# VectorE's SBUF-only instructions as scalar_tensor_tensor, half of the attention's products on GpSimd, new instruction orders

**Profiler page.** The page is one execution under the profiler, slowest core; times in us unless marked ns, Lnnn a source line. Parts: engine busy times, 40 slices in busy tenths (PEclk is TensorE's granted clock), DMA queues, the critical chain, the costliest instruction groups (busy, mean ns, idle before and its releaser), DMA issues.

```text
span 1028.1 us, 6967 instructions; the slowest of 8 cores (1014.8 to 1028.1 us)
## 1 busy us (share of the span) xinstructions
PE 746.8 (73%) x2396; PEld 427.6 (42%) x2396; DVE 739.4 (72%) x937; ACT 561.3 (55%) x468; POOL 284.7 (28%) x114
## 2 busy tenths in 40 slices
PE   4778987799999897415899999986234447431777
PEld 2356664345666645203456566443100122110545
DVE  4469996758889687796456576599988878875732
ACT  2667660466354341101056885934989779999301
POOL 0237773022334230420221210222315314150000
PEclk9669999878888978856688888899565659875989
DMA  8000000202221000055012217000170070000000
GB/s 263 9 1 1 0 1 0 83 0 62 66 76 43 1 0 0 1 107 118 2 60 64 63 54 87 1 0 1 67 76 1 1 82 0 1 0 0 21 1 20
DMA packets 18291, 36.82 MB, mean 36 GB/s; under 512 B 2104, under 2 KB 12864, under 8 KB 17872
## 3 DMA queue, kind: packets, MB, share of 16 engines
q1 hardware_dynamic: 18256, 36.38, 15.7%
HBM read 32.17 MB, written 4.19 MB: 35 GB/s over the span
## 4 chain that ended last, share of the span: by engine, by line
PE 25%; DVE 15%; ACT 11%; issue 2%; POOL 0%; DVEq 0%
PE pb L1389 6%; PE pb L1377 6%; DVE score L885 3%; DVE n_c L892 3%; PE pb L1405 2%; DVE score L879 2%; ACT score L1144 2%; ACT aux L1128 2%; PE pb L1474 2%; PE pb L1415 2%; ACT aux L1134 2%; ACT score L1149 2%; PE pa L1463 2%; ACT score L1139 1%; PE pb L1493 1%
## 5 line engine op out<-in xcount | busy, mean ns | idle before, releaser
L1207 POOL TENSOR_TENSOR aux<-score 128x2048 f32<-128x2048 f32 x32 | 116.0, 3630 | 306.3 <-DVE score L879 306.3
L1377 PE MATMUL pb<-mt,w 128*128 128x512 f32 x256 | 134.7, 678 | 0.1
L1389 PE MATMUL pb<-w,h 128*128 128x256 f32 x512 | 130.1, 415 | 0.0
L98 ACT ACT_TABLE_LOAD x61 | 78.3, 1283 | 76.3 <-PEq L429 74.5
L1389 PEld LDWEIGHTS pb<-w,h 128*128 128x128 f32 x512 | 107.8, 211 | 25.3 <-issue 8.1
L879 DVE TENSOR_SCALAR score<-pa 128x512 f32<-128x512 f32 x128 | 84.2, 684 | 41.1 <-PE pa L1463 32.1
L1474 PE MATMUL pb<-score,v_n 128*32 128x512 f32 x256 | 40.7, 794 | 77.3 <-DVE v_n L905 77.3
L1463 PE MATMUL pa<-q_stack,k_stack 128*128 128x512 bf16 x128 | 55.7, 462 | 53.6 <-DVE score L879 51.3
L885 DVE TENSOR_TENSOR score<-score,aux 128x2048 f32<-128x2048 f32 x32 | 74.5, 2365 | 13.8 <-ACT aux L1134 13.8
L1377 PEld LDWEIGHTS pb<-mt,w 128*128 128x128 f32 x256 | 55.2, 217 | 67.3 <-issue 64.0
L1274 PE MATMUL pb<-h 128*128 128x256 f32 x256 | 66.4, 411 | 13.7 <-DVE state L644 10.1
(11 more groups left out here) (191 smaller groups left out, 1303.0 us busy)
## 6 DMA issues: line engine op xcount, KB each, us to landing
w<-in_w SPq DMA_DIRECT2D x32, 512.0 KB, 3.6
q_stack<-qk_parts SPq DMA_DIRECT2D x32, 128.0 KB, 8.4
k_stack<-qk_parts SPq DMA_DIRECT2D x32, 128.0 KB, 9.1
qk_parts<-w_in_xa SPq DMA_DIRECT2D x1, 1536.0 KB, 5.1
qk_parts<-w SPq DMA_DIRECT2D x1, 1536.0 KB, 5.1
w_in_xa<-in_x SPq DMA_DIRECT2D x2, 512.0 KB, 4.3
w_in_xa<-in_w_in SPq DMA_DIRECT2D x1, 1024.0 KB, 7.7
out<-x_res SPq DMA_DIRECT2D x2, 512.0 KB, 3.0
```

The lines of the kernel that those rows point to most:

```text
L98: self.act.preload_act_table_set(name)
L1207: pool.tensor_tensor(att["aux"][:, h % HG], s, s, ALU.mult).then_inc(cos_squared, 1)
L1377: last = pe.matmul(bank, w_1[:, e % 2, k, f * P:(f + 1) * P], mt[:, k], start=k == 0, stop=k == KD - 1)
L1389: last = pe.matmul(pd[:, j // 2, (j % 2) * D:(j % 2 + 1) * D], h1[:, e % 2, f, j * P:(j + 1) * P], w_2[:, e % 2, f, :], start=f == 0, stop ...
```

**Old kernel.**

| | before |
|---|---|
| time, median of 3 runs (us) | 1034.75 (1034.32 to 1036.32) |
| profiled execution, time (us) | 1029.91 |
| profiled execution, span of the slowest core (us) | 1028.1 |
| TensorE busy | 746.8 us, 73% |
| VectorE busy | 739.4 us, 72% |
| ScalarE busy | 561.3 us, 55% |
| GpSimd busy | 284.7 us, 28% |

**Reference program.**

```python
q = _l2norm(to_heads(q))
k = _l2norm(to_heads(k))
v = to_heads(v)
cos = jnp.einsum('bhsd,bhtd->bhst', q, k)
g_dist = jnp.arccos(jnp.clip(cos, -1.0 + EPS, 1.0 - EPS)) * SPHERE_RADIUS
attn_score = (1.0 + g_dist / BANDWIDTH ** 0.5) ** (-D_INTRINSIC - ALPHA)
n_r = jnp.sum(attn_score, axis=-1)
n_c = jnp.sum(attn_score, axis=-2)
k_tilde = (n_r ** (-A))[..., :, None] * attn_score * (n_c ** (-A))[..., None, :]
probs = k_tilde / jnp.maximum(jnp.sum(k_tilde, axis=-1, keepdims=True), 1e-12)
out = jnp.einsum('bhst,bhtd->bhsd', probs, v)
```

**Modification.** Many VectorE instructions that read and write SBUF alone become `scalar_tensor_tensor`: products as (a * 1.0) * b, copies and a cast as max of a tile with itself, maxima with a constant as the same maximum twice, the normalization of `layer_apply` with the factor as a broadcast tensor. The products of even heads go to GpSimd, which runs them in its order of squares and products; those of odd heads stay on VectorE, and their one semaphore becomes two. `val` is kept by heads instead of by tokens. The orders of the second and the last block are made anew on all engines (in the diff only those of ScalarE and GpSimd in the last block).

```diff
     act.activation(rstd, rstd, ACT.Exp, scale=-0.5).then_inc(rstd_ready, 1)
 
 
+def pair_op(dve, out, a, b, op):
+    return dve.scalar_tensor_tensor(out=out, in0=a, scalar=1.0, in1=b, op0=ALU.mult, op1=op)
+
+
 def layer_apply(dve, out, x, mv, rstd):
 
     for j in range(J):
-        last = dve.tensor_scalar(out[:, j, :], x[:, j, :], mv[:, j, 0:1], rstd[:, j:j + 1],
-                                 ALU.subtract, ALU.mult)
+        last = dve.scalar_tensor_tensor(out=out[:, j, :], in0=x[:, j, :], scalar=mv[:, j, 0:1],
+                                        in1=rstd[:, j:j + 1].to_broadcast([P, D]), op0=ALU.subtract, op1=ALU.mult)
     return last
 
 
...
     "third": {
...
-        "act": ("x5 a4 x2 w2 x1 w4 a1 x1 a2 x1 a1 x1 w1 x2 w2 x1 w1 x3 w1 x2 a1 w1 a1 x1 a2 w1 x1 w3 a1 w2 a3 w6 a4 "
-               "w5 a1 w1 x1 a2 x1 a1 w1 x2 w4 x2 a1 x1 w1 a3 x1 w5 a1 w1 a3 w6 x8 "),
-        "pool": ("a12 x4 a20 "),
+        "act": ("x6 a4 x1 w3 x1 w2 x1 w1 a1 x1 a2 x1 a1 x4 w1 x1 w1 x2 w1 x1 w3 a2 x1 a2 w2 x1 w3 a1 w1 a3 w6 a4 w5 "
+               "x4 a1 w1 x1 a3 w4 x1 w1 a1 w1 x1 a3 x1 w5 a1 w1 a3 w6 x8 "),
+        "pool": ("a23 x4 a41 "),
...
-        val = sb("val", [NB, J, D])
+        val = sb("val", [NB, H, J, DH])
...
-        ratio_ready = sem("ratio_ready")
+        ratio_pool = sem("ratio_pool"); ratio_dve = sem("ratio_dve")
...
-                        chb.step(dve.tensor_tensor(r_p[:], r_p[:], r_m[:].unsqueeze(2).to_broadcast([P, J, E]), ALU.mult))
+                        chb.step(pair_op(dve, r_p[:], r_p[:], r_m[:].unsqueeze(2).to_broadcast([P, J, E]), ALU.mult))
...
-                        dve.tensor_tensor(r_w[:], r_w[:], r_m[:].unsqueeze(2).to_broadcast([P, J, E]), ALU.mult).then_inc(rw_ready, 1)
+                        pair_op(dve, r_w[:], r_w[:], r_m[:].unsqueeze(2).to_broadcast([P, J, E]), ALU.mult).then_inc(rw_ready, 1)
...
-                        dve.tensor_tensor(val[:, w.seq, j], w.bank[:, 1, 0:D], b_qkv[:, 2 * D:], ALU.add).then_inc(qkv_taken, 1)
+                        dve.tensor_tensor(val[:, w.seq, :, j], w.bank[:, 1, 0:D].rearrange("p (h d) -> p h d", d=DH),
+                                          b_qkv[:, 2 * D:].rearrange("p (h d) -> p h d", d=DH), ALU.add).then_inc(qkv_taken, 1)
...
-                        dve.tensor_scalar(ss[:], ss[:], 1e-24, None, ALU.max).then_inc(ss_ready, 1)
+                        dve.scalar_tensor_tensor(out=ss[:], in0=ss[:], scalar=1e-24, in1=ss[:], op0=ALU.max, op1=ALU.max).then_inc(ss_ready, 1)
 
                     def t_norm():
                         w = qkv
                         dve.wait_ge(rn_ready, 1)
                         q4 = w.qk.rearrange("p j (h d) -> p (j h) d", d=DH)
-                        dve.tensor_tensor(q4, q4, ss[:].rearrange("p j h -> p (j h)").unsqueeze(2).to_broadcast([P, J * 2 * H, DH]),
+                        pair_op(dve, q4, q4, ss[:].rearrange("p j h -> p (j h)").unsqueeze(2).to_broadcast([P, J * 2 * H, DH]),
...
-                        chq.step(dve.tensor_copy(part(1), w.rest))
+                        chq.step(pair_op(dve, part(1), w.rest, w.rest, ALU.max))
...
                     def t_ratio(h):
-                        s = att["score"][:, h // HG % 2, h % HG]
-                        dve.wait_ge(part_ready, h // 2 + 1)
-                        dve.tensor_tensor(s, s, att["aux"][:, h % HG], ALU.mult).then_inc(ratio_ready, 1)
+                        if h % 2:
+                            s = att["score"][:, h // HG % 2, h % HG]
+                            dve.wait_ge(part_ready, h // 2 + 1)
+                            pair_op(dve, s, s, att["aux"][:, h % HG], ALU.mult).then_inc(ratio_dve, 1)
 
...
 
                         h = (g % NG) * HG + 2 * hf
-                        n_c, v_n = att["n_c"][:, 2 * hf:2 * hf + 2], att["v_n"]
+                        n_c = att["n_c"][:, 2 * hf:2 * hf + 2].rearrange("p h j -> p (h j)")
+                        v_n = att["v_n"][:, 2 * hf:2 * hf + 2].rearrange("p h j w -> p (h j) w")
                         cht.sync()
                         cht.step(dve.reciprocal(n_c, n_c))
                         if hf == 0 and g >= 1:
                             dve.wait_ge(pv_mm, g)
-                        cht.inc(dve.tensor_tensor(v_n[:, 2 * hf:2 * hf + 2, :, 0:DH],
-                                                  val[:, g // NG, :, h * DH:(h + 2) * DH].rearrange("p j (h d) -> p h j d", d=DH),
-                                                  n_c.unsqueeze(3).to_broadcast([P, 2, J, DH]), ALU.mult))
-                        dve.tensor_copy(v_n[:, 2 * hf:2 * hf + 2, :, DH:DH + 1], n_c.unsqueeze(3)).then_inc(v_ready, 1)
+                        cht.inc(pair_op(dve, v_n[:, :, 0:DH], val[:, g // NG, h:h + 2].rearrange("p h j d -> p (h j) d"),
+                                        n_c.unsqueeze(2).to_broadcast([P, 2 * J, DH]), ALU.mult))
+                        pair_op(dve, v_n[:, :, DH], n_c, n_c, ALU.max).then_inc(v_ready, 1)
 
                     def t_o_turn(g):
...
-                        cht.step(dve.tensor_scalar(d_m[:], d_m[:], 1e-12, None, ALU.max))
+                        cht.step(dve.scalar_tensor_tensor(out=d_m[:], in0=d_m[:], scalar=1e-12, in1=d_m[:], op0=ALU.max, op1=ALU.max))
                         cht.step(dve.reciprocal(d_m[:], d_m[:]))
-                        cht.step(dve.tensor_tensor(d_m[:], d_m[:], d_n[:], ALU.mult))
+                        cht.step(pair_op(dve, d_m[:], d_m[:], d_n[:], ALU.mult))
...
                         xs = x_res[:, s]
-                        cho.inc(dve.tensor_tensor(xs, xs, b_out[:].unsqueeze(1).to_broadcast([P, J, D]), ALU.add))
+                        cho.inc(pair_op(dve, xs, xs, b_out[:].unsqueeze(1).to_broadcast([P, J, D]), ALU.add))
 
...
                         tables.use(ATAN)
-                        act.wait_ge(ratio_ready, g * HG + 2 * hf + 2)
+                        act.wait_ge(ratio_pool, 2 * g + hf + 1)
+                        act.wait_ge(ratio_dve, 2 * g + hf + 1)
                         act.activation(pair(g, hf), pair(g, hf), ACT.Arctan).then_inc(atan_done, 1)
...
 
-                            pool.wait_ge(ratio_ready, h - HG + 1)
+                            pool.wait_ge(ratio_dve if h % 2 else ratio_pool, (h - HG) // 2 + 1)
                         pool.tensor_tensor(att["aux"][:, h % HG], s, s, ALU.mult).then_inc(cos_squared, 1)
 
-                    run("pool", name, streams, skip=skip, weigh=weigh, p_weigh=p_weigh, t_qkv=t_qkv, t_square=t_square)
+                    def t_ratio(h):
+                        if h % 2 == 0:
+                            s = att["score"][:, h // HG % 2, h % HG]
+                            pool.wait_ge(part_ready, h // 2 + 1)
+                            pool.tensor_tensor(s, s, att["aux"][:, h % HG], ALU.mult).then_inc(ratio_pool, 1)
+
+                    run("pool", name, streams, skip=skip, weigh=weigh, p_weigh=p_weigh, t_qkv=t_qkv, t_square=t_square, t_ratio=t_ratio)
 
...
```

More of the change, by code:

```diff
@@ L156 @@
     "second": {
[7 rows of a table removed]
+        "pe": ("l7 x1 l1 x1 l2 x2 l1 x2 l1 x1 l1 x3 l1 x2 l1 x4 l1 x5 l1 x1 l2 x1 l1 x5 l1 x3 l1 x2 l1 x2 l1 x3 l1 "
+               "x2 l1 x5 l1 x3 l1 x2 l1 x4 l1 x1 l1 x4 l1 x2 l1 x3 l1 x4 l2 x8 l1 x3 l1 x7 l1 x1 l1 x2 l1 x1 l1 x2 "
+               "l2 "),
+        "dve": ("l4 x1 l2 x1 l2 x3 l1 x2 l1 x2 l5 x1 l1 x2 l1 x3 l2 x2 l1 x1 l3 x3 l1 x2 l1 x1 l1 x2 l1 x1 l1 x1 l1 "
+               "x1 l2 x1 l1 x7 l1 x1 l1 x2 l1 x1 l1 x2 l1 x1 l1 x1 l2 x3 l2 x3 l2 x2 l1 x7 l1 x1 l2 x1 l2 x4 l1 x3 "
+               "l1 x8 l1 x4 l1 x7 l8 "),
+        "act": ("l1 x1 l6 x1 l3 x1 l6 x1 l2 x1 l2 x2 l1 x1 l3 x1 l2 x1 l1 x1 l1 x5 l1 x3 l1 x1 l1 x1 "),
+        "pool": ("l13 x1 l1 x3 l3 "),
     },
     "third": {
[13 rows of a table removed]
[13 rows of a table added]
     },
```

**Forecast.** VectorE, then ScalarE, was taken to bound the last block's attention. Of some 45 us leaving VectorE, 15 to 22 us counted on the path; the lower end plus about 2 us for parallel products gave 17 us: 1018 us, range 1001 to 1036.

**After the run.** New time over old: 1.011, so slower.

The kernel became slower: 1046.49 us median (1045.25 to 1047.64) against 1035.36 us (1034.32 to 1036.32) in the same session, a ratio of 1.011 with a 95% interval of 1.0093 to 1.0126. The profiled executions lie further apart than the medians: 1047.64 us (span 1045.8) against 1029.91 us (span 1028.1).

What follows compares the result with a forecast made beforehand.

Steps and rivals of the forecast that it cites:

- The place that bounds the kernel: Last block's attention: VectorE busy 47.81 of 50 us from 700 to 750 us, then ScalarE 48 from 850 to 950 us.
- The price of a product on GpSimd: Last block's attention: 16 products at about 3630 ns each, estimated by squares of the same shape, 58 us more on GpSimd.
- One on each engine at once (3.6 us): Ahead of each arctangent, two products in series on VectorE (4.7 us) become one each on VectorE and GpSimd, 3.6 us.
- The fall of the maximum on 16 elements to 174 ns: Last block: as scalar_tensor_tensor it no longer waits for GpSimd, falling from 1079 to 174 ns, 7 us over 8.
- 45 us leave VectorE: Over the last block: 37.8 us of products plus 7 us of maxima; about a third to a half counted on the path.
- The stronger rival: Saturated ScalarE stretch: ScalarE waits for GpSimd's products, each 1.3 us longer; new orders add TensorE waits; about 1046 us; slower: 0.13.
- the forecast of about 17 us less: Whole gain, from the last block's attention: lower end of 15 to 22 us plus about 2 us for parallel products.

**Why the prediction was wrong, and what the change did.**

The main cause is that a product on GpSimd and the product beside it on VectorE do not run at once. With the products of even heads on GpSimd the four products of a group take 13.2 us in four of the eight groups, where VectorE alone made them in 8.9 us when nothing came between, and they stand ahead of ScalarE's arctangents in a stretch where ScalarE has next to no slack. ScalarE's idle time for one such group went from 1.84 to 6.15 us, and its waits for products over the last block from 24.0 to 43.1 us. The part of the kernel from the experts' end to ScalarE's last exponential went from 319 to 333 us, 2 or 3 us of it by estimate with a granted clock of 0.70 to 0.72 instead of 0.72 to 0.73. Two runs size it. The products of even heads moved alone, with forms and the other engines' orders as before, took that part to 337 us. The changed kernel with VectorE's odd products replaced by an instruction of the same length that takes no turn with GpSimd (a sum over one tile) brought it to 310 to 322 us, by the clock of the core, with orders and forms unchanged.

- **The place that bounds the kernel** was right: VectorE's and ScalarE's work in the attention, with ScalarE saturated late (48 of each 50 us before). The arctangents' waits were named as what could be shortened; they are what became longer.
- **The price of a product on GpSimd** was the first step that failed. It was put at 3630 ns, after the squares of the same shape. A square reads one tile, the product two. Without turns the product took 4550 ns, and with them 5959. The profile before had the right row in its list of costliest groups: GpSimd's sum of two different tiles in the Mamba part, 2362 ns for 1024 elements, twice which is 4.7 us (the first row under this list). The Trainium skill, page "GPSIMD Engine Reference", section "3.1 Elementwise — side-by-side cycle accounting", gives 4497 ns for a tensor_tensor addition of 2048 fp32 elements on GpSimd; the trace of the run without turns agrees with 4550 ns for the product.
- **"One on each engine at once (3.6 us)"** was the step that turned the sign. The traces show turns: a GpSimd product that starts with VectorE's ends after 6.6 us, VectorE's 2.2 us and its own 4.4. Of the 16 products 11 paid this, and four of the eight groups paid it twice in a row. The trace before had shown it too: a VectorE product that began while GpSimd squared, at 557.13 us, took 4.00 us instead of 2.28 (the other two rows under this list). The Trainium skill, page "SBUF — State Buffer", section "SBUF: two separate sides", says that a VectorE instruction with two SBUF inputs and a GpSimd instruction that reads SBUF exclude each other, and that the one that starts later blocks until the other is done; the trace agrees, with 4.00 us for that product and 6.6 us for GpSimd's.
- **The fall of the maximum on 16 elements to 174 ns** in the new form, the third failed step, did not come. The maximum on 16 elements was rightly read as waiting for GpSimd, but the form is not what waits. In the new form it took 1447 ns in the changed kernel, and 1134 ns with the forms changed alone; with GpSimd busier, the product on 16 elements beside it went from 174 to 1322 ns, and to 1323 ns in the old form too. In that part of the kernel the new forms alone cost little or nothing (317 to 321 us at 0.72 to 0.73, against 319 to 321), so they explain little of the loss there.
- **"45 us leave VectorE"** came to nothing: its product groups fell by 23.7 us, four small groups grew by 19.8 us through waits for GpSimd, and its busy time is 739.4 us before and 740.0 us after.
- **The stronger rival** that the prediction named, at about 1046 us, gives the measured time (1046.49 us). Its mechanism, ScalarE waiting for slower products in the saturated part, is the one that the traces show; but it put the product at only 1.3 us above VectorE's where it was 3.6 us above (5959 and 2365 ns), it lacked the turns, and the waits for TensorE that it had the new orders add did not come: VectorE's in the last block were 139 us before and 137 us after. That its number met the measured one is in part luck.
- **Had the prices been as forecast**, the forecast of about 17 us less would have had the right direction: with the even product at 3600 ns and no turns for the odd one, that part took 310 us at a clock of 0.71 against 319 us before at 0.73. The 9 us are about half of the 17. The time relative to the kernel before was 0.976 (0.965 to 0.988), but at a mean granted clock of 0.79 against 0.77 to 0.78, so part of that is the clock.

```profile
L1177 POOL TENSOR_TENSOR y<-y,state 128x1024 f32<-128x1024 f32 x15 | 35.4, 2362 | 110.5 <-DVE state L681 110.5
...
555.38 3.60 POOL L1207 TENSOR_TENSOR aux<-score 128x2048 f32<-128x2048 f32 x1 [24.06 <-DVE score L879]
557.13 4.00 DVE L885 TENSOR_TENSOR score<-score,aux 128x2048 f32<-128x2048 f32 x1
```

Three things stay open. With the changed kernel's forms and orders, but the products of even heads back on VectorE, that part took 334 us, no less than after the change: the new orders put other work between VectorE's products. The new orders were not run alone, and what orders made for products on VectorE would be worth was not tried. The orders are not a loss beside the split, since split and orders without the forms took 330 us (clock 0.72 to 0.73) and the split alone 337 us (0.71). Next, the new forms alone, with the products on VectorE, cost some 6 or 7 us of the whole kernel: cores at a granted clock of 0.840 took 991.2 to 993.9 us instead of 984.6 to 985.7. Little of that lies in the part above, and after the change the kernel reaches the experts' end as before, at 637 us instead of 638; what the forms add to the change's own time is not shown. And the profiled execution was slower by 17.7 us, the medians by 11.1: some 5 us of the former lie behind the last exponential, at a granted clock of 0.81 instead of 0.92. In all runs that last part goes with the clock, from 68.4 us at 0.92 to 78.5 us at 0.78. Whether the change has a hand in that clock is not shown.

**What to carry to other kernels.**

Before work goes from VectorE to GpSimd, look in the trace at what both do at that moment: in these traces a VectorE product of two SBUF tiles and a GpSimd product or square ran one after the other, and a pair "in parallel" cost the sum (6.6 us for 2.2 and 4.4). Price the GpSimd instruction by a row with as many different tiles, not only of the same shape. A wait of this kind is shown inside an instruction's duration, so look for small instructions with long means (16 elements in over 1 us) and for the spread of one group's durations.

**What the runs showed of the hardware.**

- GpSimd's tensor_tensor on 2048 fp32 elements takes 3.60 us when both operands are one tile and 4.55 us when they are two.
- VectorE's tensor_tensor and scalar_tensor_tensor on 2048 elements, the maximum by tensor_scalar on 16 elements and a copy of 8 elements all wait for GpSimd: one instruction took up to 6.6, 6.7, 4.0 and 4.5 us in these runs, where the shortest took 2.3, 2.3, 0.17 and 0.16 us. Its tensor_reduce on 2048 elements never did: 2268 to 2287 ns over 32 of them in the changed kernel.
